# A decoder layer on one core: the order of scores, maxima and norms inside an attention step

**Profile.** The page is one execution under the profiler, slowest core; times in us unless marked ns, Lnnn a source line. Parts: engine busy times, 40 slices in busy tenths (PEclk is TensorE's granted clock), DMA queues, the critical chain, the costliest instruction groups (busy, mean ns, idle before and its releaser), DMA issues.

```text
span 591.6 us, 22154 instructions
## 1 busy us (share of the span) xinstructions
PE 534.5 (90%) x7747; PEld 400.9 (68%) x7748; DVE 386.6 (65%) x1275; ACT 336.2 (57%) x870; POOL 347.4 (59%) x475
## 2 busy tenths in 40 slices
PE   6878999999999999998999999979999999999980
PEld 4445565565765666666666767759999999999530
DVE  6758787786777678668676576665666544445095
ACT  2536576665765665676666766636554555555143
POOL 5737487743534863864658356866766544444384
PEclk9969999999999999999999999979999999999995
DMA  5331532151475340250301231012223322222393
GB/s 156 98 102 36 141 104 79 39 154 53 145 205 162 95 131 20 72 154 26 102 28 49 74 90 42 30 42 56 74 78 97 83 69 56 57 55 64 98 252 89
DMA packets 68785, 52.58 MB, mean 89 GB/s; under 512 B 8752, under 2 KB 65077, under 8 KB 68690
## 3 DMA queue, kind: packets, MB, share of 16 engines
q1 hardware_dynamic: 62994, 41.92, 26.0%
q0 software_dynamic: 4352, 8.53, 4.4%
q10 hardware_dynamic: 1344, 0.85, 0.5%
HBM read 33.10 MB, written 18.64 MB: 87 GB/s over the span
## 4 chain that ended last, share of the span: by engine, by line
PE 56%; DVE 19%; issue 8%; DMA 5%; SPq 4%; POOL 4%; ACT 3%; POOLq 0%; ACTq 0%; DVEq 0%
DVE nmp L1307 8%; PE S L1057 8%; PE AV L864 7%; PE ST L830 5%; PE SM L1083 4%; PE AV L1083 4%; PE W L912 4%; PE SM L889 3%; PE ST L836 3%; PE AV L969 2%; DVE onorm L1318 2%; PE W L934 2%; DMA expert_out<-va,ks 2%; PE SM L877 1%; DMA ks<-routed 1%
## 5 line engine op out<-in xcount | busy, mean ns | idle before, releaser
L1128 ACT ACTIVATE prob<-ST 128x512 f32<-128x512 f32 (+1 forms) x256 | 138.3, 591 | 67.2 <-PE ST L836 66.6
L1307 DVE TENSOR_REDUCE nmp<-S 128x4 bf16<-128x308 f32 (+1 forms) x251 | 139.0, 575 | 52.0 <-PE S L796 51.3
L1257 ACT ACTIVATE va<-S,b1s 128x128 f32<-128x128 f32 x284 | 81.2, 369 | 68.9 <-PE S L1057 68.3
L1919 POOL DMA_INDIRECT expert_out<-va,ks x71 | 69.8, 983 | 60.7 <-DVE va L1633 51.3
L830 PE MATMUL ST<-nmt,onesr 32*77 32x128 bf16 (+1 forms) x1024 | 74.3, 219 | 16.0 <-DVE nmp L1307 13.9
L830 PEld LDWEIGHTS ST<-nmt,onesr 32*77 32x77 bf16 (+1 forms) x1024 | 53.8, 102 | 50.0 <-issue 42.7
L864 PE MATMUL AV<-prob,va 77*32 77x128 f32 (+1 forms) x2048 | 83.3, 281 | 0.0
L1057 PE MATMUL S<-va 128*128 128x128 f32 x568 | 77.7, 281 | 2.0 <-DVE va L1620 1.0
L1849 POOL DMA_INDIRECT routed<-pay,dest x64 | 66.2, 1035 | 17.4 <-issue 15.7
L1057 PEld LDWEIGHTS S<-va 128*128 128x128 f32 x568 | 70.7, 196 | 3.2 <-issue 2.5
L864 PEld LDWEIGHTS AV<-prob,va 77*32 77x32 f32 (+1 forms) x2048 | 48.6, 110 | 22.2 <-ACT prob L1128 13.7
(11 more groups left out here) (278 smaller groups left out, 1161.2 us busy)
## 6 DMA issues: line engine op xcount, KB each, us to landing
ks<-routed SPq DMA_DIRECT2D x72, 65.0 KB, 1.9
q2s<-q_parts SPq DMA_DIRECT2D x32, 128.0 KB
qs<-q_parts SPq DMA_DIRECT2D x20, 128.0 KB
ks<-k_parts SPq DMA_DIRECT2D x20, 128.0 KB, 2.8
k2s<-k_parts SPq DMA_DIRECT2D x32, 77.0 KB
xin<-x SPq DMA_DIRECT2D x8, 256.0 KB, 3.5
q_parts<-q2part SPq DMA_DIRECT2D x8, 256.0 KB, 2.1
w1s<-w SPq DMA_DIRECT2D x8, 256.0 KB, 4.0
```

Source lines behind the costliest of these rows:

```text
L1128: act.activation(prob[0:st.keys, j, :], ST[j % 2][0:st.keys, :], ACT.Exp, scale=SCALE).then_inc(s_exp, 1)
L1257: last = act.activation(ht[:, (c + 1) % 4, q, :], S[k][:, q * P:(q + 1) * P], ACT.Gelu, bias=b1s[:, bass.ds(b + q, 1)])
L1307: V.tensor_reduce(nmp[:, st.at % 2, row_tile(p), 0:NB], bank[:, 0:NB * st.keys].rearrange("p (b k) -> p b k", b=NB), AX.X, ALU.max, negate ...
L1919: pool.indirect_dma_start(out=expert_out, out_offset=bass.IndirectOffsetOnAxis(ap=xr[:, at % ROUND, D + 1:D + 2].bitcast(U32), axis=0), in ...
```

**Timings so far.**

| what | value |
|---|---|
| time, median of 3 runs | 596.3 us (595.45 to 597.44) |
| the profiled execution's own time | 593.73 us |
| span of its profile | 591.6 us |
| TensorE (PE) busy | 534.5 us, 90% |
| VectorE (DVE) busy | 386.6 us, 65% |
| GpSimd (POOL) busy | 347.4 us, 59% |
| ScalarE (ACT) busy | 336.2 us, 57% |
| chain that ended last, by engine | PE 56%, DVE 19%, issue 8%, DMA 5% |

**Task.**

```python
x = x + attn(layernorm(x))              # self attention, rotary q and k, biases
x = x + cross_attn(layernorm(x), ctx)   # keys and values from 77 context rows
n = layernorm(x)
logits = n @ Wg + bg                    # 8 experts
top2_vals, top2_idx = top_k(logits, 2)
combine = softmax(top2_vals)            # spread over the two experts
y = gelu(n @ W1[e] + b1[e]) @ W2[e] + b2[e]
x = x + layernorm(n + sum(combine * y)) * gamma + beta

# attention of one head
p = softmax(q @ k.T / sqrt(8)); out = p @ v; out = concat_heads(out) @ Wp + bp
```

**Change tried.** The two scores that stood around one block's shifted products are now made together: in the first two of the four blocks of a half step both are of the first bank, in the last two of the second bank, and each bank has its own wait for the maxima. VectorE takes the fourth maximum before the norm of the rows. The turn of the normed rows goes one step later, behind the first half step; the copy of the turned rows stands behind the first two exponentials, the projection before the second half step, and the residual before the third maximum. The first two steps get 6 filler products each. A scatter waits for TensorE's half step of the same number, and the set-up of the cross values starts one step later.

```diff
+        FIRST_IDLE = 6
...
                 pe.wait_ge(s_exp, NJ * st.at + 2 * m)
-                if beside:
-                    if m == 0:
-                        rows_there(beside)
-                    pe.wait_ge(s_max, NJ * beside.at + 2 * m)
+                if beside and m == 0:
+                    rows_there(beside)
+                    if beside.at == AHEAD:
+                        pe.wait_ge(s_max, NJ * AHEAD)
...
+                def beside_scores(b):
+                    p = 2 * m + b // 2
+                    if b % 2 == 0 and (m or beside.at > AHEAD):
+                        pe.wait_ge(s_max, NJ * beside.at + p - 1)
+                    for k in range(2):
+                        score(beside, p, 2 * (b % 2) + k)
...
                     if beside:
-                        score(beside, 2 * m, b)
+                        beside_scores(b)
...
-                    if beside:
-                        score(beside, 2 * m + 1, b)
...
                 shifted(st, 0, after)
                 if last:
-                    projected(last)
+                    rows_turned(last)
                 background(st, 0)
-                if before:
+                if st.at < AHEAD:
+                    dense(FIRST_IDLE, AV[:, 2 * L:4 * L])
+                elif before:
                     dense(idle_at(st, 1), AV[:, 2 * L:4 * L])
...
                 background(st, 1)
+                if last:
+                    projected(last)
                 shifted(st, 1, after)
...
                 values(st, 0)
-                if before:
-                    rows_turned(before)
                 background(st, 3)
...
+            rows_turned(STEPS[-2])
+            values(STEPS[-1], 1)
             projected(STEPS[-2])
-            values(STEPS[-1], 1)
...
+                exps(st, 0)
+                exps(st, 1)
                 if last:
                     rows_out(last)
-                exps(st, 0)
-                exps(st, 1)
...
-                if last:
-                    residual(last)
...
                 background(st, 1)
+                if last:
+                    residual(last)
                 if after:
                     maxima(after, 2)
+                    maxima(after, 3)
                 if before:
                     norm_rows(before)
-                if after:
-                    maxima(after, 3)
...
                 for g, i, k in jobs_at(n, ("scatter", place)):
+                    pool.wait_ge(s_st[1], NJ // 2 * n + place + 1)
                     scatter(g, i, k)
...
-                if n in (1, 2):
-                    set_up_values(n - 1)
-                if n == 3:
+                if n in (2, 3):
+                    set_up_values(n - 2)
+                if n == 4:
                     set_up_later()
```

**Predicted.** The prediction took TensorE as nearly full in the 60-odd attention steps, its remaining idle time there visibly waits for VectorE's maxima and norm. It summed 596.3 - 9 - 1 + 2 = 588.3 us and predicted 588.5 us, range 582 to 597.

**After the run.** Run time went down by 1.9%.

The changed kernel took 584.5 us (median of 10 runs, 581.0 to 588.2) beside 595.9 us of the kernel before (median of 10 runs). The ratio is 0.981, with a 95% interval of 0.978 to 0.984: faster by 11.4 us. The profiled execution took 585.4 us, and its span is 583.6 us, 8.0 us less than that of before.

What follows compares the result with a forecast made beforehand.

Steps and rivals of the forecast that it cites:

- Half of the 17.6 us of waits: TensorE's waits in the attention steps for VectorE's maxima (11.5 us) and norm (6.1 us): at most 17.6 us gain, about 9 counted.
- 2 us of loss on the projection: Before the second half step: projection waits behind the turned rows' copy, about 0.5 us in steps without background work; 2 us loss.
- part of the gain would come back: In the attention steps: part returns as waits for ScalarE or VectorE's pace (70 to 75% busy), so only half is counted.
- 1 us for the fillers: First two steps: fillers may keep up TensorE's clock, which falls after idle time; 1 us gain, as TensorE waits for data anyway.
- The scatters off the path: The scatters' new waits for TensorE's half steps are off TensorE's path; no cost entered in the sum.

**Why the prediction was right, and which of its steps were wrong.**

The prediction said 588.5 us, range 582 to 597, faster; it was 584.5 us. The direction and the range hold. The forecast gain was 7.8 us, the measured one is 11.4 us. The numbers for "57 steps" below run from the 5th to the 62nd of the 64 attention steps, counted by ScalarE's copy of the sums, in one profile of each kernel.

*The main cause.* It is the end of the attention step. Before, TensorE finished the values, waited for VectorE's norm, turned the normed rows, and then waited for VectorE's fourth maximum before the next half step: 46.0 us in 57 steps from the end of the values to the next half step, 14.3 us in the changed kernel. Of the 31.7 us between them 9.4 us are the turn itself, which costs that much in its new place; 22.3 us are waits and gaps that are gone. Both VectorE results were due at the same place, one after the other. The change takes the turn away from there and brings the maxima earlier, and it needs both: with the turn, its copy, the projection and the residual put back the kernel took 597.5 us (ratio 1.009 to the kernel before), with the old order of the scores and of the norm and the fourth maximum put back 601.0 us (1.013), beside a ratio of 0.981 with all in place. Of these two parts of the maxima either one is enough: with the scores alone put back the ratio was 0.982, with the norm alone put back between the third and the fourth maximum 0.984.

*Half of the 17.6 us of waits, about 9 us.* The prediction took TensorE's listed waits for the maxima (11.5 us) and for the norm (6.1 us) and counted half of their sum as gain. The net of the 57 steps is 9.9 us, but that the number fits is luck: more than the listed waits went (22.3 us, and 3.4 us around the projection), and more came back (13.9 us before the turn of the sums, 2.0 us in other work). The step that added the two waits as prices that fall one by one was wrong. They are one chain: with only the maxima earlier the wait for the norm grew from 6.1 to 23.2 us, and with only the turn later the wait for the maxima grew from 11.5 to 18.8 us.

*What comes back.* The prediction put 2 us of loss on the projection, which would wait for ScalarE's copy of the turned rows and hold up the second half step where there is no background work. That wait didn't come: TensorE's idle time in front of the projection's products is 1.0 us in all between 50 and 380 us. The prediction also said that part of the gain would come back as waits for ScalarE or for VectorE's pace, without saying where; it came back as a wait for VectorE, behind the second half step. The projection's result lies in the columns of PSUM into which the sums are turned next, VectorE has to add it to the residual first, and TensorE waits for that, 14.9 us in 25 steps between 50 and 380 us. In a step without this wait the order is (start us, us, engine, line, instruction):

```profile
204.54 0.22 PE L899 MATMUL SM<-c,three_ones 96*128 96x128 bf16 x1
...
204.80 0.29 DVE L1346 TENSOR_TENSOR x2all<-SM,x 128x128 f32<-128x128 f32 x1 [1.17 <-PE SM L899]
...
205.11 0.86 DVE L1319 TENSOR_REDUCE nmp<-S 128x4 bf16<-128x308 f32 x2
...
205.26 0.44 PE L886 MATMUL SM<-idf,ots 128*128 128x128 f32 x2
...
205.89 0.25 DVE L1328 RECIPROCAL rden<-SM 128x16 f32<-128x16 f32 x1
...
206.17 0.29 DVE L1330 TENSOR_TENSOR onorm<-SM,rden 128x128 f32<-128x128 f32 x1
...
206.74 0.23 PE L841 MATMUL ST<-nmt,onesr 32*128 32x128 bf16 x2
```

The projection ends, the residual follows at 204.80, and the sums are turned at 205.26, behind it. Both maxima (205.11) and the norm (206.17) are through before the next half step starts at 206.74. The next step has the wait:

```profile
210.32 0.22 PE L899 MATMUL SM<-c,three_ones 96*128 96x128 bf16 x1
...
210.88 0.22 PE L847 MATMUL ST<-qs,ks 32*128 32x128 f16 x2
...
211.02 0.75 DVE L1377 SCALAR_TENSOR_TENSOR q2part<-W,bqk,q2part 128x512 f16<-128x512 f32 x1 [0.40 <-ACT q2part L1192]
...
211.69 0.28 DVE L1346 TENSOR_TENSOR x<-SM,xin 128x128 f32<-128x128 f32 x1
...
212.12 0.41 PE L886 MATMUL SM<-idf,ots 128*128 128x128 f32 x2 [1.02 <-DVE x L1346]
```

Here the residual starts 1.15 us behind the projection's end, because the change put it behind VectorE's background work (L1377, the rows of a projection), and VectorE runs its list in order. So it is in all 25 steps with the wait: there the residual starts 0.4 to 1.6 us behind the projection, and in 36 of the 37 steps without a wait at most 0.25 us. Whether the residual ahead of the background work would save the 14.9 us, no run shows. The Trainium skill, page "PSUM — Partial Sum Buffer", section "PSUM bank collisions raise a hardware error", says that two engines may not touch one bank in the same 32 partitions at the same time, reads and other columns of the bank included. No run here shows a collision; by that rule other columns of the same bank would not spare this wait.

*The start, 1 us for the fillers.* The prediction counted 1 us for filler products that keep TensorE's clock up in the first steps. By the 5th step the profile had won 4.3 us, and the fillers are not shown to have given any of it: with them taken out the kernel took 581.6 us (ratio 0.978), with the clock still at its upper level. A part that the prediction didn't price is the later set-up of the cross values. With the set-up put back alone the kernel took 586.5 us (ratio 0.985, about 2.4 us more): its memset ran beside the four instructions that normalise a group, one of them took 1.94 us instead of 0.34 us, and by the 5th step 2.3 us were lost. Another part is the gain of the steps themselves: the four steps behind the first take 25.5 us with the turn put back, 25.1 us with the maxima put back, and 22.6 us in the changed kernel, beside 27.4 us in the kernel before. That one ran partly at the lower clock, which made one projection 1.7 us longer; why the clock fell there and not in the others stays open. The 4.3 us themselves are uncertain: two kernels with the same instructions up to there, the changed one and the one without the scatters' waits, reach the first copy of the sums at 37.57 and 35.18 us.

*The scatters off the path.* The prediction held that the scatters' new waits cost TensorE nothing. This stands: without them the kernel took 581.2 us (ratio 0.977), not to be told from the changed kernel.

*What the prediction did not see: the end.* Of 14.2 us won by the 62nd step 1.9 us are lost again in the last two steps. The residual stands behind VectorE's background work there too, and in the last steps that work is the routing of the last groups. The changed kernel, VectorE and then TensorE:

```profile
373.10 0.48 DVE L1504 TENSOR_REDUCE x2t<-qs 1x40 f32<-1x320 f32 x1
373.61 0.22 DVE L1420 CAST topf<-topi 128x8 f32<-128x8 uint32 x1
...
375.35 0.23 DVE L1479 CAST tab<-x2t 1x160 int32<-1x160 f32 x1
375.51 0.27 DVE L1346 TENSOR_TENSOR x2all<-SM,x 128x128 f32<-128x128 f32 x1
```

```profile
374.26 0.22 PE L847 MATMUL ST<-q2s,k2s 32*77 32x128 f16 x2
375.93 0.41 PE L886 MATMUL SM<-idf,ots 128*128 128x128 f32 x2 [1.45 <-DVE x2all L1346]
```

TensorE stands 1.45 us for a residual that waits behind the routing. From the 62nd to the 64th step the six other kernels with the late turn took 13.2 to 17.8 us and the changed one 13.4 us, the two with the early turn 11.4 and 11.5 us. Behind it the granted clock is at its lower level for 13.7 us (from 377.2 us), where the kernel before spent 6.8 us (from 393.2 us).

Between the 21st and the 41st scatter of the experts' tiles the profile of the changed kernel loses another 3.2 us (46.6 instead of 43.4 us), with waits for rows from memory of 3.8 us instead of 1.0 us between 400 and 520 us. All seven experiments, whose experts' code is the same, took 44.5 to 47.0 us there, so the profile of before is the fastest of nine; why it is, stays open. The two profiles differ by 8.0 us where the medians differ by 11.4 us, since the profiled execution of the kernel before (593.7 us) is 2.2 us below its median and that of the changed kernel (585.4 us) 0.9 us above.

**What to carry to other kernels.**

When an engine waits twice for the same other engine at the same place in its list, look whether the two waits are one chain: here shortening one made the other grow, and each half of a good change measured as a loss when it was tried by itself. Move both, then look for the next use of the same buffer, since the result that was moved later is now due right before it. And look at what a moved instruction stands behind on its own engine in every kind of step: here a residual behind background work cost 14.9 us, 1.45 us of them in one of the last steps.

**What the runs showed of the hardware.**

Two things were not expected.

A long GpSimd memset held up VectorE's tensor_scalar over SBUF until it ended. With the set-up of the cross values put back one step earlier, the memset ran from 35.23 to 37.04 us; the normalising instruction that ran ahead of it took 0.34 us (to 35.26 us), the next two, on record from 35.18 and 35.44 us, ended at 37.12 and 37.19 us, and the last, which started at 37.11 us, took 0.33 us. In the kernel before, the first started 0.13 us behind the memset and ended at 34.07 us, 0.08 us behind its end. The Trainium skill, page "SBUF — State Buffer", section "SBUF: two separate sides", says that VectorE in its two-port modes and GpSimd hold a shared pair of ports in turn, each for a whole instruction, while the other is fully blocked. For the long memsets the traces agree: the blocked instructions end right behind the memset. Not every pair shows it: the short memset behind each long one (0.24 us, from 37.10 us) did not hold up the last normalising instruction, and the maxima and statistics that ran beside a memset of the same size in the changed kernel (42.89 to 44.70 us) took their usual 0.68 and 0.28 us.

Products of different row groups of TensorE start out of the order of the program. In the changed kernel both scores of a block are issued before the block's second pair of products, but the trace has, in order of start:

```profile
206.75 0.22 PE L797 MATMUL S<-ks,qs 32*128 32x128 f16 x1
...
206.80 0.23 PE L847 MATMUL ST<-qs,ks 32*128 32x128 f16 x2
206.82 0.21 PE L797 MATMUL S<-ks,qs 32*128 32x128 f16 x1
```

The second score, in the same 32 rows as the first, starts 0.07 us behind it, and the pair in other rows, issued behind both, starts no later than it (206.80 and 206.81 beside 206.82 us). That fits the steps: putting both scores of a block together changed the stream of half steps from 47.9 to 48.5 us in 57 steps.
